# Attention with group norms on one core: another order of the key maxima, and a pair of probability blocks added on VectorE

**Profile.** The page is one execution under the profiler, slowest core; times in us unless marked ns, Lnnn a source line. Parts: engine busy times, 40 slices in busy tenths (PEclk is TensorE's granted clock), DMA queues, the critical chain, the costliest instruction groups (busy, mean ns, idle before and its releaser), DMA issues. The chain is left out here.

```text
span 2621.8 us, 45702 instructions
## 1 busy us (share of the span) xinstructions
PE 2558.9 (98%) x16296; PEld 1688.5 (64%) x16296; DVE 1874.1 (71%) x2687; ACT 1313.6 (50%) x2428; POOL 1928.0 (74%) x1097
## 2 busy tenths in 40 slices
PE   4999999999999999999999999999999999999997
PEld 3888866666666666666666666666666666665575
DVE  6357577778777777778877777777777777782567
ACT  3344455555555555555555555555555555555313
POOL 1022468988878888988888988888889888888504
PEclk9999999999999999999999999999999999999999
DMA  5374565555567655555666555556665555555643
GB/s 187 97 219 166 197 189 109 125 117 118 117 137 175 151 121 117 117 123 119 142 167 157 122 113 124 115 118 141 164 163 121 113 119 118 114 114 121 170 162 128
DMA packets 192059, 361.10 MB, mean 138 GB/s; under 512 B 50402, under 2 KB 71584, under 8 KB 191840
## 3 DMA queue, kind: packets, MB, share of 16 engines
q0 software_dynamic: 55296, 201.35, 37.9%
q1 hardware_dynamic: 136544, 156.90, 18.3%
HBM read 97.48 MB, written 59.24 MB: 60 GB/s over the span
## 5 line engine op out<-in xcount | busy, mean ns | idle before, releaser
L214 DVE SCALAR_TENSOR_TENSOR p_run_max<-banks,p_aa_col,p_run_max 128x512 f32<-128x512 f32 x1984 | 1324.5, 743 | 385.9 <-PE banks L1165 345.7
L1283 ACT ACTIVATE p_probs_a<-banks 128x512 f32<-128x512 f32 x1536 | 826.7, 598 | 707.6 <-PE banks L1222 675.6
L1222 PE MATMUL banks<-p_q_hl,p_k_hl 64*128 64x512 f32 x6144 | 1156.9, 393 | 3.9 <-ACT p_probs_a L1283 3.4
L1436 POOL TENSOR_TENSOR p_den_pool<-p_den_pool,p_probs_a 128x1024 f32<-128x1024 f32 x384 | 984.6, 2564 | 23.1
L1222 PEld LDWEIGHTS banks<-p_q_hl,p_k_hl 64*128 64x128 f32 x6144 | 845.7, 184 | 141.9 <-issue 58.6
L1165 PE MATMUL banks<-p_q_max,p_k_max 64*128 64x512 f32 x1964 | 719.7, 406 | 0.8 <-DVE p_run_max L214 0.8
L1222 PE MATMUL banks<-p_q_ext,p_k_ext 64*128 64x512 f32 x2048 | 699.1, 389 | 0.0
L1232 PE MATMUL banks<-p_probs_a,p_v 128*64 128x512 f32 x3072 | 685.8, 595 | 0.0
L1436 POOL TENSOR_TENSOR p_den_pool<-p_den_pool,p_probs_b 128x1024 f32<-128x1024 f32 x192 | 498.3, 2596 | 9.2
L1232 PEld LDWEIGHTS banks<-p_probs_a,p_v 128*64 128x64 f32 x3072 | 212.1, 137 | 413.4 <-issue 394.0
L1445 POOL DMA_DIRECT2D p_den_dma<-p_probs_a x288 | 252.9, 878 | 239.8 <-ACT p_probs_a L1283 76.9
(11 more groups left out here) (121 smaller groups left out, 1823.5 us busy)
## 6 DMA issues: line engine op xcount, KB each, us to landing
p_den_dma<-p_probs_a POOLq DMA_DIRECT2D x320, 512.0 KB, 4.4
p_den_dma<-p_probs_b POOLq DMA_DIRECT2D x64, 512.0 KB, 4.9
q_scratch<-p_qk_st SPq DMA_DIRECT2D x32, 512.0 KB, 2.7
k_scratch<-p_qk_st SPq DMA_DIRECT2D x32, 512.0 KB, 2.7
p_k_hl<-k_scratch SPq DMA_DIRECT2D x32, 512.0 KB
p_q_hl<-q_scratch SPq DMA_DIRECT2D x32, 512.0 KB, 5.1
p_half<-x_in SPq DMA_DIRECT2D x8, 1024.0 KB, 11.4
v_scratch<-p_v_st SPq DMA_DIRECT2D x32, 256.0 KB, 2.2
```

The source lines that it names most:

```text
L214: return nc.vector.scalar_tensor_tensor(out=run_max[:, h, :], in0=scored, scalar=own, in1=run_max[:, h, :], op0=ALU.add, op1=ALU.max)
L1222: last = nc.tensor.matmul(scores[:, jt % 2, h, :], weight, moving, start=(term == 0), stop=(term == 3))
L1283: nc.scalar.activation(prob(jt)[:, h, :], scores[:, jt % 2, h, :], ACT.Exp, scale=0.25).then_inc(probs_ready, 1)
L1436: nc.gpsimd.tensor_tensor(den_pool[:, slot, :, :], before, prob(jt), ALU.add).then_inc(pool_added, 1)
```

**Starting point.**

| what | before |
|---|---|
| time, median of 3 | 2624.29 us |
| profiled execution: its own time, its span | 2623.64 us, 2621.8 us |
| granted TensorE clock, mean | 0.996 |
| TensorE (PE) busy | 2558.9 us, 98% |
| VectorE (DVE) busy | 1874.1 us, 71% |
| ScalarE (ACT) busy | 1313.6 us, 50% |
| GpSimd (POOL) busy | 1928.0 us, 74% |
| attention stage (first to last score matmul) | 336.2 to 2449.5 us |

**Task.**

```python
x = x + attention(gn(x), wq, wk, wv, wo)
# per head: AA = sum(q*q); sim = -(AA_i + AA_j - 2 q.k) * d**-0.5
# out = softmax(sim) @ v; then the 1x1 convolution with wo
x = x + einsum('bchw,cd->bdhw', gn(x), banded_filter)   # 63 taps, circular
```

**Modification.** The two heads' maxima get separate orders: head 1 runs one block ahead of head 0, starts in slots 0 and 2, and all its maxima go to the ring; of head 0 the last two blocks' maxima go to the late banks. The turn moves from ahead of the last batch's scores to the values of batch 1, ahead of block 20. Blocks 27 (from the DMAs) and 28 (from GpSimd) of each tile are added by VectorE into a buffer of their own, behind the maxima of the last batch, and this is joined to the sum by one more add. GpSimd has 19 blocks left, the DMAs 11. The base address in SBUF is rounded to 128 bytes and not to 512.

```diff
+TURN_JT = BATCHES[LAST][0] - 2
-MAX_SLOTS = {11: ((4, 9, 14, 19, 25, 31, 37, 43, 48, 52), (0, 5, 10, 15, 21, 27, 33, 39, 45, 50)),
-             10: ((4, 9, 14, 19, 25, 31, 37, 42, 47), (0, 5, 10, 15, 21, 27, 33, 39, 44))}
+MAX_SLOTS = {11: ((4, 10, 16, 22, 27, 33, 39, 45, 51, 53, 54), (0, 2, 7, 13, 18, 24, 30, 36, 42, 47, 53)),
+             10: ((4, 10, 16, 22, 27, 33, 39, 45, 48, 49), (0, 2, 7, 13, 18, 24, 30, 36, 42, 47))}
+TAKE_ORDER = {n: [(0, 1)] + [pair for i in range(n - 1) for pair in ((i + 1, 1), (i, 0))] + [(n - 1, 0)]
+              for n in MAX_SLOTS}
+DVE_JTS = (27, 28)
-DMA_JTS = [j for j in range(JT) if j % PSLOTS in DMA_SLOTS]
-POOL_JTS = [j for j in range(JT) if j % PSLOTS not in DMA_SLOTS]
+DMA_JTS = [j for j in range(JT) if j % PSLOTS in DMA_SLOTS and j not in DVE_JTS]
+POOL_JTS = [j for j in range(JT) if j % PSLOTS not in DMA_SLOTS and j not in DVE_JTS]
...
-        base = -(-nc.sbuf_base // 512) * 512
+        base = -(-nc.sbuf_base // 128) * 128
...
-                    uses += [("max", tile, b, i, h) for i in range(blocks - 1) for h in (1, 0)]
+                    uses += [("max", tile, b, i, h) for i, h in TAKE_ORDER[blocks][:-2]]
...
+        def late(b, i, h):
+            return h == 0 and i >= BATCHES[b][1] - 2
...
-                if i == BATCHES[b][1] - 1:
-                    wait(pe, probs_ready, 2 * (JT * tile + sum(BATCHES[b]) - 2) + h + 1)
-                    out = late_bank(b, h)
+                if late(b, i, h):
+                    which = i - (BATCHES[b][1] - 2)
+                    wait(pe, probs_ready, 2 * (JT * tile + sum(BATCHES[b]) - 2) + which + 1)
+                    out = late_bank(b, i)
...
-                    if b == LAST:
-                        turn(tile + 1)
...
-                        for h in (1, 0) if i == 5 * blocks - 1 else (0, 1):
-                            if i in MAX_SLOTS[blocks][h] or i == 5 * blocks - 1:
+                        for h in (1, 0) if i >= 5 * blocks - 2 else (0, 1):
+                            if i in MAX_SLOTS[blocks][h]:
...
                     for jt in range(first, first + blocks):
+                        if jt == TURN_JT:
+                            turn(tile + 1)
                         times_v(tile, jt)
...
                 nc.vector.tensor_tensor(den_sum[:, :, :], den_dma[:, slot, :, :], den_pool[:, slot, :, :],
+                                        ALU.add).then_inc(den_paired, 1)
+                wait(dve, den_paired, tile + 1)
+                wait(dve, dve_added, tile + 1)
+                nc.vector.tensor_tensor(den_sum[:, :, :], den_sum[:, :, :], den_dve[:, :, :],
                                         ALU.add).then_inc(den_summed, 1)
...
+            def add_pair(tile):
+                a, b = DVE_JTS
+                wait(dve, probs_ready, 2 * (JT * tile + b + 1))
+                wait(dve, den_summed, tile)
+                nc.vector.tensor_tensor(den_dve[:, :, :], prob(a), prob(b), ALU.add).then_inc(dve_added, 1)
...
                     if b == LAST and tile:
                         invert(tile - 1)
+                    if b == LAST:
+                        add_pair(tile)
                     if b == 0 and tile:
                         sum_denominators(tile - 1)
```

More of the change, by code:

```diff
@@ L198, in taken, with taken_before, taken_early @@
         def taken(tile, b, i, h):
-            return UNITS * tile + 2 * (BATCHES[b][0] + i) + 2 * BATCHES[LAST][1] + 1 - h + 1
+            return taken_before(tile, b) + TAKE_ORDER[BATCHES[b][1]].index((i, h)) + 1
+        def taken_before(tile, b):
+            return UNITS * tile + 2 * BATCHES[b][0] + 2 * BATCHES[LAST][1]
+        def taken_early(i, h):
+            return 2 * i + 1 - h + 1
         def taken_for(tile, jt):
-            return UNITS * (tile - 1) + 2 * (jt + 1)
+            for b, (_, blocks) in enumerate(BATCHES):
+                later, first = taken_in(b)
+                if first <= jt < first + blocks:
+                    return taken(tile - later, b, jt - first, 0)
         def taking(tile, b):
@@ L518, in take @@
                         i, h = which
-                        count = taken(-1, LAST, i, h)
+                        count = taken_early(i, h)
                         dve.wait_ge(max_ready, count)
@@ L643, in give @@
                         elif before == "next":
-                            pe.wait_ge(max_read, taken(-1, LAST, *of))
+                            pe.wait_ge(max_read, taken_early(*of))
                         else:
@@ L689, in program @@
         den_sum = at(own + 32768, "p2_den_sum", [P, 2, CH])
+        den_dve = at(own + 47360, "p2_den_dve", [P, 2, CH])
         out_raw = at(own + 36864, "p2_out_raw", [P, 2, CH])
@@ L701, in program @@
         pool_added = sem("p2_pool_added")
+        dve_added = sem("p2_dve_added")
+        den_paired = sem("p2_den_paired")
         den_summed = sem("p2_den_summed")
@@ L1071, in ring_bank, with late_bank @@
             return ring[:, place[use] % RING, :]
-        def late_bank(b, h):
-            return scores[:, sum(BATCHES[b]) % 2, h, :]
+        def late_bank(b, i):
+            first, blocks = BATCHES[b]
+            return scores[:, (first + blocks) % 2, i - (blocks - 2), :]
+        def late(b, i, h):
+            return h == 0 and i >= BATCHES[b][1] - 2
         @block.sync
@@ L1170, in bank_free @@
                 if place[use] < RING:
-                    wait(pe, max_read, taken(-1, LAST, BATCHES[LAST][1] - 1, 0))
+                    wait(pe, max_read, taken_early(BATCHES[LAST][1] - 1, 0))
                     return
@@ L1214, in score @@
                     if taking(*before):
-                        wait(pe, max_read, taken(*before, BATCHES[before[1]][1] - 1, h))
+                        wait(pe, max_read, taken(*before, BATCHES[before[1]][1] - 2 + h, 0))
                 if term == 3 and jt == 0:
@@ L1278, in exponentials @@
                     j = (jt - PSLOTS) % JT
-                    if j in POOL_JTS:
+                    if j in DVE_JTS:
+                        wait(act, dve_added, before + 1)
+                    elif j in POOL_JTS:
                         wait(act, pool_added, POOL_OPS * before + pool_ops_through(j))
@@ L1319, in maxima @@
                 later, first = taken_in(b)
[L1320 to L1330, removed]
+                for i, h in TAKE_ORDER[BATCHES[b][1]]:
+                    wait(dve, max_ready, taken(tile, b, i, h))
+                    if first + i == 0:
+                        wait(dve, max_turned, tile + later)
+                    else:
+                        wait(dve, max_read, taken(tile, b, i - 1, h) if i else taken_before(tile, b))
+                    scored = late_bank(b, i) if late(b, i, h) else ring_bank("max", tile, b, i, h)
+                    maximum_of(first + i, h, scored).then_inc(max_read, 1)
             def row_maxima(tile):
@@ L1462, in _ @@
                         add_in_flight(tile, DMA_JTS.index(jt), jt)
-                    elif POOL_JTS.index(jt):
+                    elif jt in POOL_JTS and POOL_JTS.index(jt):
                         add(tile, POOL_JTS.index(jt), jt)
```

**After the run.** The edit hardly moved the run time (+0.25%).

The changed kernel takes 2631.73 us (median of 13 runs, 2624.84 to 2637.38) against 2625.4 us before (13 runs, 2621.17 to 2630.67). The ratio is 1.0025, 95% interval 1.0016 to 1.0035: slower by a quarter of a per cent, where 1.3% faster was forecast.

What follows compares the result with a forecast made beforehand. TensorE was taken to bound the attention stage. A gain of 40 to 50 us over 31 tiles, less 10 to 15 for the second sum and a few for remaining stalls, gave 2592 us, range 2568 to 2620.

Steps and rivals of the forecast that it cites:

- the gain of the new order: Attention scores: new order of the maxima saves 1.2 to 1.6 us a tile; with the turn, 40 to 50 over 31 tiles.
- the second sum, charged 10 to 15 us: VectorE between batch 0's and batch 1's maxima: slower cases start the next maxima 1 to 2 us late; costs 10 to 15 us.
- TensorE bounds the stage, and maxima late on VectorE reach it: Attention stage: TensorE's matmuls run with hardly a gap, about 66 us a tile; TensorE inherits late maxima.
- The surplus of a batch: A batch's scores: 13.1 us against 12.5 to 12.65 for 55 slots; the surplus of 0.45 to 0.6 is VectorE's.
- The prediction's argument from the ring of three banks: Slot 52's last ring maximum needs the 17th read, ending about 12.1 us in, where slot 50 is due at 11.4.
- The turn, 0.1 us a tile: The turn no longer stands before a batch's first score, which saves 0.1 us a tile.
- The pair's own add in VectorE's idle stretch is free: VectorE behind the last batch's maxima: the pair's 128x1024 add falls in idle time and costs nothing.
- the strongest way to the other side: Both sums stretch to 5 us in most tiles beside GpSimd, VectorE 2 to 3 us late: about 2650 us; slower given 0.07.
- GpSimd and the DMAs get lighter, and nothing waits for them: GpSimd and the DMAs lose work, but nothing waits for them at the end of a tile; no gain counted.

**Why the prediction was wrong.**

The forecast was 2592 us, 1.3% faster; measured were 2631.7 us, 0.25% slower. The main cause is the second sum of denominators on VectorE: it follows the first directly, both are stretched from 1.2 us to about 4 us by GpSimd's instructions beside them, and in 18 of 30 tiles VectorE then takes batch 1's maxima 0.8 to 2.5 us late, which makes TensorE's batch 0.8 to 2.3 us longer, and 3.9 in one tile. Without that sum the kernel took 2602.8 us. With the sum kept but GpSimd held back while both sums run, it took 2607.6 us, so it is the meeting with GpSimd and not the add's own length that costs. With one sum alone the meeting costs nothing: it still took 3.5 us in the median in the kernel without the second, and no batch 1 was late. The miss of about 40 us has two terms: the gain of the new order, forecast at 40 to 50 us, was 14 in the undisturbed batches of the profile, and the second sum, charged 10 to 15 us, cost 28 to 30; some 8 us came back in the last tile and behind the attention.

**TensorE bounds the stage, and maxima late on VectorE reach it.** This held: nearly the whole chain of waits is TensorE's, and where VectorE was late the batch grew.

**The surplus of a batch, put at 0.45 to 0.6 us and at VectorE's door.** This term failed, in size by about three times and in its cause. The sum took 55 slots of 0.23 us for the whole of a batch; but undisturbed batches of the changed kernel take 12.93 us, and those of ten blocks 11.80. The difference of 1.13 us for five slots gives 0.226 a slot, and 55 of these are 12.43, so 0.5 us of a batch lies beside its slots. The new order won 0.16 us a batch, about 0.48 us a tile where 1.2 to 1.6 was forecast. Nor was it mostly VectorE's: with its maxima cut to half their columns the old order gained 0.05 to 0.07 us a batch. What the old order has and the new one has not is a wait of TensorE for a probability of ScalarE, 0.24 us 10.4 us into batches 0 and 1 and 0.25 us in the last slot of batch 2. The prediction's argument from the ring of three banks was that the maximum of slot 52 must wait for a read that ends 12.1 us into the batch. The wait exists, but the prediction set the due time of slot 50, 11.4 us, beside it; slot 52 is due at 52 times 0.23, 12.0 us, so by its own figures only 0.1 us was to be had.

**The turn, 0.1 us a tile.** Nothing: batch 1's values took 9.80 us before, with the turn behind them, and 9.80 us after, with it inside. Batch 0's, as many and without a turn, took 9.59 in both kernels.

**The pair's own add in VectorE's idle stretch is free.** This held. With that add in place and only the second sum gone, the kernel was within 1.5 us of the one with the pair left out altogether (2602.8 and 2601.4).

**The second sum, charged 10 to 15 us.** The mechanism was named, both in the sum and as the strongest way to the other side, but it was priced by the old spread of one sum, with a median of 2.0 us. That median hung on phase. Before, GpSimd ran late by amounts that changed from tile to tile (its first DMA of a tile 2.6 to 14.9 us after the start). In the 7 tiles in which it was on time (2.6 us) the sum had a median of 4.3 us, in the 24 others 1.9. With a block less it is on time in 25 of 32 tiles, and its normalisation and the adds behind it then fall on the very stretch of the sums. The first sum's median went from 2.0 to 4.0 us and the second came to 3.8. By the run without it, the second sum cost 28.9 us; in the profiled spans batch 1 lost 27.7 us. The Trainium skill, page "SBUF — State Buffer", section "Who interferes with whom", says that a VectorE instruction with two inputs in SBUF contends with a GpSimd instruction that reads SBUF, and one with a single SBUF input, outside the modes that use two ports, does not. The trace agrees: the sums go from 1.21 to 4.92 us, while the maxima, with one large input in PSUM, stay between 0.71 and 0.75 us.

**GpSimd and the DMAs get lighter, and nothing waits for them.** The prediction gave this no weight, and without it the new order gains nothing. With the new order and GpSimd's full load the kernel took 2635.0 us, with runs from 2619 to 2646; with the same order and the two blocks left out, 2601.4 us. At the shorter tile GpSimd and its DMA chain fell behind (first DMA of a tile 11.8 us after the start in the mean, 21.7 at worst, where 6.1 and 14.9 were seen before). In the worst tiles ScalarE then waited for a probability slot and VectorE's sum came so late that batch 1 was late too; more of the time went in the last tile and behind it, and part of it is in no trace. The order needs the relief, and the relief was paid for with the second sum.

**The end.** The last tile became 6 us shorter (67.4 to 61.4), 5.3 of them in its batch 1, where ScalarE waits for the output weights. Their load stands behind GpSimd's normalised output and starts 15.2 us after the tile's start in place of 17.4; the rest of the gain was not traced. The prediction did not see this, and it hides part of the loss.

**What to carry to other kernels.**

Before an operation is moved to an engine with idle time, look at the stretch that it lands in: its deadline, and which engine's instructions meet it there and stretch it; a median taken from the old kernel holds only for the old phases. A change that shortens the bounding engine's period has to be checked against the second busiest chain too, here GpSimd and its DMAs, whose backlog is read from when it issues the first transfer of each tile. An engine that gets lighter can also begin to meet another one in every tile, as GpSimd did here. And the fixed part of a stage is had by comparing two lengths of it, before a surplus over the counted slots is called a stall.

**What the runs showed of the hardware.**

A waiting VectorE add can lose to two GpSimd instructions in a row: issued at 1218.63 it ran only when both the normalisation (1218.30, 1.57 us) and the add behind it (1219.53, 2.65 us) were over, and took 4.63 us. It also lost to one that was recorded as starting after it: the second sum is recorded at 1223.30, GpSimd's add at 1223.77 with its usual length of 2.67 us, and the sum ended 1.1 us behind that add. The same is seen in 18 of the 32 second sums, with GpSimd's add recorded 0.03 to 0.47 us after the sum's start. The Trainium skill, page "SBUF — State Buffer", section "SBUF: two separate sides", has the shared ports go to whichever of the two starts first; by the recorded starts this case differs, and the measurement decides. No run here shows how a recorded start of GpSimd, whose times are rough, lies to the moment at which it takes the ports; its add at 1223.77 is recorded while its DMA issue of 1223.16, 0.88 us long, still runs. The GpSimd add that came next was itself stretched, to 3.16 us; where VectorE's sum came first, such an add took up to 3.34 us.
